# Attention to last stage without a meeting of engines, the output bias loaded beside attention, and the second output projection in the banks of the last layer

## The edit

The meeting is taken out: TensorE goes on from the last values of attention to the first projection, and the DMA engines wait for what they need (`pv_mm`, `den_ok`). The output bias row is loaded during attention, into memory that lives through both stages. The matmul of the last denominators comes after the first quarter of the first projection, in another bank (`psS[2]`). The projection of tile 1 goes into `psF`, so that it need not wait until tile 0 has been read out of `psY`. The turn of the first quantised tile moves from step 1 into the projection of step 2, after its third quarter. VectorE's wait for `bqB` moves to where it is first read.

```diff
+    obr = A3(nc.sbuf_tensor("obr", [128, 512], BF16))      # was in the last stage's memory
...
 # SyncE
         load_ctx(0)
         store_ctx(NT - 2)
         store_ctx(NT - 1)
-        e.wait_ge(stage_end, 3)
+        e.wait_ge(den_ok, NT)
         e.dma_start(bqB[:], bqh.broadcast_to([128, 2048])).then_inc(bq_ld, 16)
         for i in range(1, 16):
             if i % 4 == 0:
                 e.wait_ge(ctx_st[i // 4], 256)
-            if i >= 2:
+            if i == 1:
+                e.wait_ge(pv_mm, NG * NT)
+            else:
                 e.wait_ge(out_mm, 4 * (i - 1))
             load_ctx(i)
...
 # GpSimd
         load_wo(3)
+        e.dma_start(obr[0:128:32, :], obrow_d.rearrange("o (r f) -> (o r) f", r=4)).then_inc(ob_ld, 16)
...
-        e.wait_ge(stage_end, 3)
-        e.dma_start(obr[0:128:32, :], obrow_d.rearrange("o (r f) -> (o r) f", r=4)).then_inc(ob_ld, 16)
+        e.wait_ge(pv_mm, NG * NT)
         for i in range(16):
             if i >= 4:
                 e.wait_ge(out_ok, i - 3)
...
 # TensorE
-        e.wait_ge(den_ok, NT)
-        e.matmul(psS[0][:, 0:512], onesm[:], accb[:], start=True, stop=True).then_inc(den_mm, 1)
-        e.drain().then_inc(stage_end, 1)
-        e.wait_ge(stage_end, 3)
+        def turn_quantised(j):
+            e.wait_ge(q_ok, j + 1)
+            if j == 0:
+                e.wait_ge(t_ok, 2)
+            else:
+                e.wait_ge(z_ev, 4 * (j - 1) + 2)
+            for dc in range(DC):
+                tr = e.transpose(psQ[:, dc * 128:(dc + 1) * 128], xq[:, dc * 128:(dc + 1) * 128], ident[:])
+                if dc % 8 == 7:
+                    tr.then_inc(xqt_mm, 1)
         e.wait_ge(ob_ld, 16)
         for i in range(18):
             if i < 16:
                 e.wait_ge(ct_ld[i % 2], 16 * (i // 2 + 1))
-                if i >= 1:
-                    e.wait_ge(t_ok, i)
+                if i == 1:
+                    e.wait_ge(ctx_ev, NT)
+                elif i >= 2:
+                    e.wait_ge(t_ok, 1 if i == 2 else i)
+                ps = psF if i == 1 else psY
...
                     mm.then_inc(out_mm, 1)
+                    if i == 0 and fg == 0:
+                        e.wait_ge(den_ok, NT)
+                        e.matmul(psS[2][:, 0:512], onesm[:], accb[:], start=True, stop=True).then_inc(den_mm, 1)
+                    if i == 2 and fg == 2:
+                        turn_quantised(0)
...
-            if 1 <= i <= 16:
-                e.wait_ge(q_ok, i)
-                if i >= 2:
-                    e.wait_ge(z_ev, 4 * (i - 2) + 2)
...
+            if 2 <= i <= 16:
+                turn_quantised(i - 1)
 # VectorE
-        v.reciprocal(rdB[(NT - 1) % 2][:], psS[0][:, 0:512])
+        v.reciprocal(rdB[(NT - 1) % 2][:], psS[2][:, 0:512])
...
-        v.drain().then_inc(stage_end, 1)
-        v.wait_ge(stage_end, 3)
...
-        v.wait_ge(bq_ld, 16)
...
-                stats(bnO, psY, c)
+                stats(bnO, psF if i == 1 else psY, c)
...
+                if j == 0 and c == 0:
+                    v.wait_ge(bq_ld, 16)
 # ScalarE
-        s.drain().then_inc(stage_end, 1)
-        s.wait_ge(stage_end, 3)
...
-                s.activation(xc[:], psY[:], AF.Identity, bias=nm[:, 0:1], scale=rstd2[:, 0:1]).then_inc(t_ok, 1)
+                s.activation(xc[:], (psF if i == 1 else psY)[:], AF.Identity, bias=nm[:, 0:1], scale=rstd2[:, 0:1]).then_inc(t_ok, 1)
```

More of the change, by code:

```diff
@@ L96, in pair @@
         return [sem(name + "0"), sem(name + "1")]
-    stage_end = sem("stage_end")
     bias_ld, fb_ld = sem("bias_ld"), sem("fb_ld")
@@ L229, in build_program @@
     wob = [A4(nc.sbuf_tensor("wob%d" % i, [128, 8192], BF16)) for i in range(3)] + [wob3]
-    A4(nc.sbuf_tensor("kept", [128, 16 * 2048 + 8192 + 2048], BF16))
+    A4(nc.sbuf_tensor("kept", [128, 16 * 2048 + 8192 + 2048 + 512], BF16))
     ctxt = [ctxt0, A4(nc.sbuf_tensor("ctxt1", [128, 2048], BF16))]
@@ L238, in build_program @@
     bqB = A4(nc.sbuf_tensor("bqB", [128, 2048], BF16))
-    obr = A4(nc.sbuf_tensor("obr", [128, 512], BF16))
     bnO = A4(nc.sbuf_tensor("bnO", [128, 24], F32))
@@ L641, in tensor_program @@
                 e.wait_ge(ct_ld[i % 2], 16 * (i // 2 + 1))
-                if i >= 1:
-                    e.wait_ge(t_ok, i)
+                if i == 1:
[3 more added lines that the diff above has]
+                ps = psF if i == 1 else psY
                 for fg in range(4):
                     r = 32 * fg
-                    e.matmul(psY[:, fg * 512:(fg + 1) * 512], onesm[r:r + 1, :], obr[r:r + 1, :],
+                    e.matmul(ps[:, fg * 512:(fg + 1) * 512], onesm[r:r + 1, :], obr[r:r + 1, :],
                              start=True, stop=False, tile_position=(r, 0))
@@ L650, in tensor_program @@
                     for dc in range(DC):
-                        mm = e.matmul(psY[:, fg * 512:(fg + 1) * 512], ctxt[i % 2][:, dc * 128:(dc + 1) * 128],
+                        mm = e.matmul(ps[:, fg * 512:(fg + 1) * 512], ctxt[i % 2][:, dc * 128:(dc + 1) * 128],
                                       wob[fg][:, dc * 512:(dc + 1) * 512], start=False, stop=(dc == DC - 1))
                     mm.then_inc(out_mm, 1)
+                    if i == 0 and fg == 0:
[3 more added lines that the diff above has]
+                        turn_quantised(0)
             if i >= 2:
```

## The program it belongs to

```python
def layer(x):                       # x: 4 x 4096 x 2048, float32
    h = layernorm(x)
    q, k, v = split(h @ Wqkv.T + b) # 16 heads of 128
    ctx = softmax(q @ k.T / sqrt(128)) @ v
    x = x + layernorm(ctx @ out_w.T + out_b)      # output projection
    xq = fake_quant(layernorm(x), 8 bits, per token)
    kq = fake_quant(kernel, 8 bits, per column)
    y = fake_quant(relu(xq @ kq + fake_quant(bias)), 8 bits, per token)
    return x + layernorm(y)                       # last layer
```

## The kernel as it stood

| what | value |
|---|---|
| time, median of 3 runs | 2922.55 us (2921.51 to 3050.46) |
| the profiled execution's own time | 2929.48 us |
| its span on the slowest core | 2927.5 us |
| TensorE busy | 2799.2 us, 96% of the span |
| VectorE, ScalarE busy | 1659.3 us (57%), 1350.1 us (46%) |
| share of TensorE in the chain that ended last | 90% |

### One profiled run, no edit

How to read it: one execution, slowest core, us unless ns; L and a number is a source line. 1 busy time by engine, 2 the same in 40 slices (tenths; PEclk the granted TensorE clock), 3 DMA queues, 4 the chain that set the end, 5 groups by cost and what they waited for, 6 DMA issues and landing times.

```text
span 2927.5 us, 41331 instructions; the slowest of 8 cores (2890.6 to 2927.5 us)
## 1 busy us (share of the span) xinstructions
PE 2799.2 (96%) x14589; PEld 1219.2 (42%) x14589; DVE 1659.3 (57%) x2243; ACT 1350.1 (46%) x1369; POOL 58.3 (2%) x106
## 2 busy tenths in 40 slices
PE   4999999999979999989999999999999988999996
PEld 2444444444434444434444444444444433444443
DVE  4545534444432111257777777777766654888887
ACT  4623300000000000078888888888888872444443
POOL 0100000000010000000000000000000000000000
PEclk9999999999989999999999999999999998999998
DMA  7565432323252212142333333332322373223231
GB/s 203 166 149 144 128 99 82 102 80 103 86 37 67 54 54 74 44 124 73 73 87 75 75 89 73 81 79 73 73 59 59 68 108 67 50 67 84 61 80 58
DMA packets 205255, 249.48 MB, mean 85 GB/s; under 512 B 119116, under 2 KB 174496, under 8 KB 192128
## 3 DMA queue, kind: packets, MB, share of 16 engines
q1 hardware_dynamic: 182744, 199.47, 24.7%
q0 software_dynamic: 17888, 44.74, 9.4%
q10 hardware_dynamic: 4424, 2.64, 0.3%
HBM read 221.88 MB, written 67.39 MB: 99 GB/s over the span
## 4 chain that ended last, share of the span: by engine, by line
PE 90%; DMA 5%; DVE 2%; ACT 1%; DVEq 1%; issue 1%; SPq 0%; ACTq 0%; POOLq 0%
PE psF L498 22%; PE psS L583 16%; PE psO L573 14%; PE psF L491 13%; PE psY L651 8%; PE psF L661 7%; PE psS L593 7%; DMA xst<-x 1%; DMA vhh<-vst 1%; DMA kst<-kern 1%; PE psT L482 1%; DMA rdB<-rdh 1%; PE psN L509 0%; DMA wvb<-x 0%; DMA rdh<-rdT 0%
## 5 line engine op out<-in xcount | busy, mean ns | idle before, releaser
L1036 ACT ACTIVATE P<-psS 128x1024 bf16<-128x1024 f32 x1024 | 992.3, 1021 | 473.6 <-PE psS L583 468.0
L498 PE MATMUL psF<-h1fm,wfc 128*128 128x512 bf16 x3072 | 674.2, 380 | 1.9 <-ACT h1fm L981 1.9
L841 DVE TENSOR_TENSOR acc<-acc,P 128x2048 bf16<-128x2048 bf16 x384 | 470.5, 1225 | 232.3 <-ACT P L1036 219.8
L583 PE MATMUL psS<-Qh,Kh 128*128 128x512 bf16 x2048 | 532.0, 382 | 0.0
L573 PE MATMUL psO<-P,Vh 128*128 128x512 bf16 x2048 | 526.6, 379 | 2.4 <-DVE rdT L820 1.5
L491 PE MATMUL psF<-wvb,h1fm 128*128 128x512 bf16 x1984 | 435.0, 382 | 16.8 <-DVE vst L703 16.6
L498 PEld LDWEIGHTS psF<-h1fm,wfc 128*128 128x128 bf16 x3072 | 297.5, 98 | 366.2 <-issue 16.5
L711 DVE TENSOR_SCALAR qk<-psF,bqkv_sb 128x512 bf16<-128x512 f32 x192 | 143.9, 751 | 366.0 <-PE psF L498 359.6
L573 PEld LDWEIGHTS psO<-P,Vh 128*128 128x128 bf16 x2048 | 200.4, 98 | 245.1 <-issue 4.4
L491 PEld LDWEIGHTS psF<-wvb,h1fm 128*128 128x128 bf16 x1984 | 194.5, 98 | 251.9 <-issue 23.9
L703 DVE TENSOR_TENSOR vst<-psF,bvB 128x512 bf16<-128x512 f32 x128 | 88.2, 691 | 350.0 <-PE psF L491 298.3
(11 more groups left out here) (117 smaller groups left out, 1411.1 us busy)
## 6 DMA issues: line engine op xcount, KB each, us to landing
xst<-x SPq DMA_DIRECT2D x24, 1024.0 KB, 8.9
wfc<-wqk POOLq DMA_DIRECT2D x32, 512.0 KB, 6.1
ktst<-kernT SPq DMA_DIRECT2D x16, 1024.0 KB, 7.5
khh<-qk SPq DMA_DIRECT2D x128, 128.0 KB, 1.8
kst<-kern SPq DMA_DIRECT2D x16, 1024.0 KB, 9.0
out<-zt SPq DMA_DIRECT2D x16, 1024.0 KB, 5.2
rdB<-rdh SPq DMA_DIRECT2D x63, 256.0 KB, 4.7
Kh<-khh SPq DMA_DIRECT2D x15, 1024.0 KB, 7.4
```

What stands on the lines that cost most here:

```text
L498: mm = e.matmul(psB[n % 4], wfc[fc % 2][:, dc * 128:(dc + 1) * 128], h1fm[:, dc * 4096 + tt * 512:dc * 4096 + (tt + 1) * 512], start=(dc = ...
L583: mm = e.matmul(psS[n % 3][:, j * 512:(j + 1) * 512], Kh[p][:, kc * 128:(kc + 1) * 128], Qh[p][:, qt * 512:(qt + 1) * 512], start=False, s ...
L841: v.tensor_add(acc[:], acc[:], P[m][:]).then_inc(acc_ok, 1)
L1036: s.activation(P[g // 2][:, g % 2 * 1024:(g % 2 + 1) * 1024], psS[n % 3][:], AF.Exp, scale=SMS).then_inc(p_exp, 1)
```

## A guess before measuring

TensorE was taken to bound the kernel where the change acts, with 90% of the last chain. 15.1 + 8.3 + 3.5 - 1.1 - 4 - 1 - 3 - 2, put near 16 to 19 us, gave 2904 us, range 2897 to 2914.

## On the chip

The edit saved 0.52% of the run time.

| what | before | changed |
|---|---|---|
| time, median of 22 runs each | 2924.43 us | 2906.26 us |
| ratio, with its 95% interval | | 0.9948 [0.9932, 0.9964] |
| profiled execution, span of the slowest core | 2927.5 us | 2901.1 us |
| TensorE busy on that core | 2799.2 us | 2790.0 us |

The kernel is faster by 0.52% (0.36 to 0.68%), some 15 us.

What follows compares the result with a forecast made beforehand.

Steps and rivals of the forecast that it cites:

- the first pause: TensorE between last values of attention and first bias matmul: 15.1 us, mostly waiting for the bias row; about 4 remain.
- the load of the first context tile: Issued at 2404.88 us, lands after 4.4 us, so TensorE still pauses about 4 us before the first projection.
- The two waits for the first banks: TensorE waiting twice for a tile to be read out of one set of banks: 8.3 us in all, removed.
- slow starts: Matmuls at 634 ns instead of 379 after pauses; the two later ones cost some 3.5 us, counted as gained.
- the turn of the first quantised tile: About 1.1 us of turning beside the two waits for the banks, taken off the gain.
- the second context load: Needed 16 us after the first projection begins, beside the residual's loads; 1 us taken off.
- the new wait: TensorE waits some 3 us because ScalarE copies the first turned tile only after centring tile 1.
- the new slow start: TensorE starting slow again after waiting for ScalarE's copy of the first turned tile: 2 us taken off.
- The two new pauses: TensorE waiting for the second context load, 1 us, and for ScalarE's copy of the first turned tile, 3 us.
- The way to the other side: Context and residual loads collide, both early projections wait over 10 us each, kernel ends at 2925 us; no separate chance.

## Review

### Why the prediction was right

The prediction was 2904 us, range 2897 to 2914, from a sum that it put at 16 to 19 us; its terms as they stand add up to 15.8. The time is 2906.26 us. The kernel is faster because TensorE, which carries 90% of the chain that ended last, waits less while the last stage fills. The filling, from the last values of attention to the end of the first multiplication in the last layer, fell from 85.2 to 68.1 us: 9.4 us of that in the first pause, 0.3 in the first projection, 7.4 behind it. After that nothing is given back: from the end of the first multiplication to the end of the kernel it is 433.7 us before and 433.4 after. Times here are means of the 8 cores, in one profiled execution of each kernel, unless a core is named.

The mechanism was the predicted one. That the sum came so close is in part luck, as its two halves were off in opposite directions: it gained 11.1 us in the first pause (9.4 measured) and 4.7 behind the first projection (7.4 measured).

- **The first pause, 9.4 us of the gain.** The prediction took it from 15.1 us, on the slowest core, to about 4, what was left of the load of the first context tile. On that core it went from 15.1 to 5.9, on the mean from 13.4 to 4.0. The load was sized too short: 4.4 us, the median of several context loads, where it took 6.1 us on the mean and 7.1 on the slowest core; in the kernel before it had taken 7.6 on its slowest core. The mean meets the 4 only because most cores issue the load earlier, 1.4 to 3.0 us ahead of the last values, where the prediction had 1.3.
- **Meeting or bias row.** The profile put all 13.4 us of that wait on the slowest core down to the load of the bias row. With the meeting out and the row loaded late, the pause was 4.8 us; with the meeting kept and the row loaded early, 6.8 us on cores 0 to 3, where it was 13.7 before. The two stood one after the other, the row's load being issued behind the meeting, and behind both hid the context load. Either part alone takes most of the pause; the sum of the two is not the gain of both.
- **The two waits for the first banks.** Before, TensorE waited twice, 4.6 and 3.7 us, until ScalarE had read a tile out of the first banks. These waits are gone as predicted, and with the second projection put back into the first banks they were back (4.9 and 4.6 us with the turn in the second; filling 76.0 instead of 68.1 us). For all that lies behind the first projection the prediction gained 8.3 us of waits and 3.5 of slow starts and took off 1.1 for the turn of the first quantised tile, 1 for the second context load, 3 for the new wait and 2 for its slow start: 4.7 us. Measured, the time from the end of the first projection to the start of the first multiplication fell from 41.3 to 33.9 us, by 7.4.
- **The terms that were mis-sized there** are the turn and the new slow start. The 1.1 us were not due: the 8.3 us are TensorE's waiting alone, and the turn, 0.9 us beside it, has only moved from the third pause into the third projection (15.2 us, where the second takes 14.3 without a slow start). And the slow start of 2 us did not come: the first multiplication took 13.8 us on all 8 cores. That was luck too: behind the pause of 3.9 us with the banks changed alone it took 15.1 to 16.7 us, and in two other runs, with the residual's first loads held back and with the bias row late, it took 16.8 and 15.2 us on one core each, behind pauses of 2.9 and 3.0 us.
- **The two new pauses** were put at 1 and 3 us; they are 2.2 and 1.6 us, and 1.2 and 2.9 on the slowest core. The sum is right, for a reason that the prediction does not give: both lie in one chain. The first multiplication needs tile 0 turned and copied, and ScalarE copies it only after centring tile 1. That chain takes 33.5 us from the end of the first projection on six cores, with second pauses from 1.2 to 2.6 us, so a longer second pause shortens the one before the multiplication. With the banks changed alone the second pause was 0 and the other 3.9 us, 33.3 in all. On the other two cores the second pause was 3.8 and 4.0 us; there nothing is left in front of the multiplication, and the stretch grows to 34.8 and 35.0 us. The prediction put the second pause down to loads that run beside each other; the rows show a late issue. SyncE issues the second context load behind the store of the last context, and that waits for the denominators' matmul, which the change itself moved behind the first quarter of the first projection. The load then took 7.1 us, and 6.7 with the first residual loads held back, so a collision with those is not shown. Another place for that matmul, or for the load of `bqB` just ahead of the context load, was not tried.
- **The way to the other side**, pauses of over 10 us because context and residual loads collide, did not come. The second context load, 16 to 18 us before where it was issued with the residual's, took 6 to 9 us when issued 12 to 17 us after the last values, with the residual's loads mostly done. With the first two residual loads held back the filling was 67.5 us, hardly less than 68.1.

The chain of the changed kernel's slowest core (start, length, what) shows those 33.5 us: from the last statistics of tile 0 (2420.75) it runs over VectorE and ScalarE alone, through the residual of tile 0, the last statistics of tile 1 and its centring, to the copy of the turned tile that releases TensorE at 2454.19.

```profile
2420.75 0.70 DVE bnO L875
...
2425.58 2.29 DVE xt L971
...
2433.64 2.29 DVE amax L893
...
2440.50 0.26 DVE mvO L917
...
2444.27 2.29 DVE xt L971
...
2449.77 2.00 ACT xc L1077
...
2453.03 1.02 ACT xqT L1057
2454.06 0.14 issue
2454.19 13.97 PE psF L678 x64
```

The slow starts are read from rows: in the projections matmuls took up to 634 ns where 379 is usual, and on the slowest core the granted clock was 0.76 over the first pause, 0.88 over the first projection and 1.00 after it, of levels of 1.2 and 2.4 GHz. The Trainium skill, "TensorE: Matmul & The Clock Gate", part 1, says that the throttled clock is the default and that activity lifts it. The trace of that core agrees: its slow matmuls of the filling stand behind the first pause, and the second projection, behind 1.2 us, has none. The length of a pause alone does not tell whether a slow start follows: on core 6 the granted clock stayed at 1.00 over pauses of 2.8 and 2.6 us and behind them, while on core 2 it was 0.60 over the 4.3 us behind a pause of 1.7 us.

### What to carry to other kernels

Where a wait is put down to one load, ask what that load itself waited for and what else would still be awaited: here 13.4 us were a load behind a meeting, and either part gone left 4.8 or 6.8 us; with both gone 4.0 us were left, ended by the first tile's load. Price a load by its own time in the trace (here 7.6 us), not by the median of its kind (4.4). In the filling of a pipeline, price the new bound as one chain from its start to its end: pauses of the engine that lie inside it share the same time. And here the saving at the seam of two stages stayed whole, 433.7 us of the last stage before and 433.4 after, as TensorE bounds that stage too (in the kernel before it is busy for 377.7 of the 400 us from 2525 us on).

### What the runs showed of the hardware that was not expected

The first context load is 512 KB, gathered by the kernel's slice in 256-byte pieces (128 values of 2 bytes). It took 5.0 to 7.6 us in the kernel before, with no residual load beside it, 5.2 to 7.7 us in the changed kernel with four loads of the residual issued behind it, the first of them 2.0 to 3.6 us later, and 4.9 to 6.7 us with the first of those held back; the means are 6.6, 6.1 and 5.5 us. The Trainium skill, "DMA: Bandwidth & Descriptors", section "Issuing engines are not separate DMA queues", says that transfers issued by different engines interleave on the same 16 DMA engines. The loads issued together in the kernel before fit that (16 to 18 us for the second context load); for the first one no cost is shown, as it took longest where no residual load was beside it. What else lengthens that load beyond the 4.2 us of the fastest was not tried.
